# Attention tiles of 128 query rows across heads in place of 112 rows of one head

### What does this kernel compute?

```python
q_hk = (hidden_q @ Wq.T).reshape(Bv, Sv, H, K)
q_big = jnp.einsum('bshk,hkq->bshq', q_hk, w_kc_q)        # then rotary embedding
q_r = jnp.einsum('bshq,hqr->bhsr', q_big, W_qr)
k_r = jnp.einsum('bld,hdr->bhlr', kv_r, W_kr)
scores = jnp.einsum('bhsr,bhlr->bhsl', q_r, k_r)
attn = jax.nn.softmax(scores, axis=-1)
ctx_c = jnp.einsum('bhsl,bld->bhsd', attn, kv_r)          # keys shared by all heads
ctx_lat = jnp.einsum('bhsd,hkd->bhsk', ctx_c, w_kc_kv)
...
return ctx @ Wo.T
# x = x + tanh(g) * attention(layernorm(x)); then the feed-forward block
```

### Which lines change?

The 16 heads x 112 rows of a batch are seen as 1,792 columns and cut into 14 tiles of 128 (448 tiles in all), so that a tile can hold rows of two heads, or of two chunks. The query parts and the transposed probabilities become strips of two chunks (896 columns, seven tiles). Chunks of 448 columns stay the unit of the loads of queries, of the context matmuls and of their splits. Every engine's loop now goes tile by tile, and the helpers `chunk_begun`, `context_slot` and `q_begun` say at which tile a chunk's work is done; a table, `SENT`, says how many heads of the output projection have been issued after each tile. The rings have the same depths.

```diff
@@ -27,7 +27,10 @@
 NCH = B * CPB
 SR, PR, LE = 3, 6, L + 1
 CT, QS = 256, 5
-EVEN = NCH - 16
+TPB = H * S // P
+PAIR = TPB // 2
+NM = B * TPB
...
-    q_parts = sb("q_parts", [P, 2, 2, CH, S], F32R)
+    q_parts = sb("q_parts", [P, 2, 2 * CW], F32R)
     kv_parts = sb("kv_parts", [LP, 2, 2, LJ, DC], F32R)
     kvT_parts = sb("kvT_parts", [P, 2, 2, LE], F32R)
     zeros = sb("zeros", [P, 4])
-    neg_max = sb("neg_max", [S, CH])
-    r_sum = sb("r_sum", [S, 2, CH])
-    probs = sb("probs", [S, PR, L])
-    pT = sb("pT", [LP, 2, 2, LJ, CH, S], F32R)
+    neg_max = sb("neg_max", [P, LAG])
+    r_sum = sb("r_sum", [P, 2, LAG])
+    probs = sb("probs", [P, PR, L])
+    pT = sb("pT", [LP, 2, LJ, 2 * CW], F32R)
...
-        return bank[0:LP, 3 + m % 2, 0:LJ * S].rearrange("p (j s) -> p j s", j=LJ)
+        return bank[0:LP, 3 + m % 2, 0:LJ * P].rearrange("p (j s) -> p j s", j=LJ)
...
+    def tile_cols(m):
+        return slice(m % PAIR * P, m % PAIR * P + P)
+
+    def chunk_cols(k):
+        return slice(k % 2 * CW, k % 2 * CW + CW)
+
+    def first_tile(k):
+
+        return k * CW // P
+
+    def last_tile(k):
+
+        return ((k + 1) * CW - 1) // P
+
+    def chunk_begun(m):
+
+        found = [k for k in (m // PAIR * 2, m // PAIR * 2 + 1) if first_tile(k) == m]
+        return found[0] if found else None
+
+    def context_slot(k):
+
+        return last_tile(k) + LAG + 2
+
+    def context_at(m):
+
+        for k in range(max(0, m // PAIR * 2 - 4), min(NCH, m // PAIR * 2 + 2)):
+            if context_slot(k) == m:
+                return k
+        return None
+
+    def prepared(m):
+
+        b = m // TPB
+        return b + 1 if m < NM and b + 1 < B else None
+
+    def q_begun(m):
+
+        k = (m - LAG) // PAIR * 2 + 2 if m % PAIR == LAG else m // PAIR * 2 + 1
+        return k if 2 <= k < NCH and m % PAIR in (0, LAG) else None
+
+    WVO_SLOTS = (4, 7, 11, 14)
...
+    def sent_through(last):
+
+        counts, q, wanted = [], 0, 0
+        for m in range(last):
+            if m >= NM:
+                wanted += H
+            elif m >= OUT_LAG:
+                wanted += (1, 2, 0, 1, 2, 0, 1)[m % PAIR]
+                if m >= NM - PAIR * TPB and m % PAIR == 0:
+                    wanted += 1
+            to = min(wanted, NT * H)
+            while to < NT * H and context_slot(CPB * overwritten_at(to // H) + to % H // CH) <= m:
+                to += 1
+            while to > q and context_slot(CPB * whole_at((to - 1) // H) + (to - 1) % H // CH) + (3 if m < NM else 1) > m:
+                to -= 1
+            edge = (q // H + 1) * H
+            if q < edge < to and m < NM:
+                to = edge
+            q = max(q, to)
+            counts.append(q)
+        return counts
+
+    OUT_LAG = 25
+    NSLOT = NM + 18
+    SENT = sent_through(NSLOT)
+
+    def sent(m):
+        return SENT[m] if m >= 0 else 0
...
         q_rest(0)
+        q_rest(1)
         kv_rest(0)
-        for n in range(NCH):
-            if 1 <= n <= CPB:
-                c = n - 1
+        for m in range(NM):
+            if m in WVO_SLOTS:
+                c = WVO_SLOTS.index(m)
                 pool.dma_start(w["Wvo"][:, c * CH:(c + 1) * CH, :, :],
                                t["wvo"][c * CH:(c + 1) * CH].rearrange("h p k d -> p h k d")).then_inc(wvo_got[c], 16)
-            divide(4 * n)
-            divide(4 * n + 1)
-            if n + 1 < NCH:
-                q_rest(n + 1)
-            divide(4 * n + 2)
-            if n % CPB == 0 and prepared(n):
-                key_sines(nc.gpsimd, early, prepared(n))
-            if n % CPB == 1 and prepared(n):
-                key_cosines(nc.gpsimd, early, prepared(n))
-            if n % CPB == 2 and prepared(n):
-                kv_rest(prepared(n))
-            divide(4 * n + 3)
+            divide(m)
+            if q_begun(m + 1) is not None:
+                q_rest(q_begun(m + 1))
+            if m % TPB == 2 and prepared(m):
+                key_sines(nc.gpsimd, early, prepared(m))
+            if m % TPB == 5 and prepared(m):
+                key_cosines(nc.gpsimd, early, prepared(m))
+            if m % TPB == 9 and prepared(m):
+                kv_rest(prepared(m))
...
-        def score(n, u):
-            b, c = at(n)
-            m = CH * n + u
-            if u == 0:
-                pe.wait_ge(q_ready, n + 1)
-                if c == 0:
-                    pe.wait_ge(kvT_ready, b + 1)
+        def score(m):
+            if chunk_begun(m) is not None:
+                pe.wait_ge(q_ready, chunk_begun(m) + 1)
+            if m % TPB == 0:
+                pe.wait_ge(kvT_ready, m // TPB + 1)
             if m >= SR:
                 pe.wait_ge(raised, m - SR + 1)
-            k_high, k_low = (kvT_parts[:, b % 2, part, :] for part in range(2))
-            c_high, c_low = (q_parts[:, n % 2, part, u, :] for part in range(2))
+            k_high, k_low = (kvT_parts[:, m // TPB % 2, part, :] for part in range(2))
+            c_high, c_low = (q_parts[:, part, tile_cols(m)] for part in range(2))
             nc.tensor.matmul(score_out(m), c_high, k_high, start=True, stop=False)
             nc.tensor.matmul(score_out(m), c_high, k_low, start=False, stop=False)
             nc.tensor.matmul(score_out(m), c_low, k_high, start=False, stop=True).then_inc(scored, 1)
 
-        def turn_probs(n, u):
-            m = CH * n + u
+        def turn_probs(m):
             pe.wait_ge(scaled, m + 1)
             if m >= 2:
                 pe.wait_ge(p_low, m - 1)
             for j in range(LJ):
-                mm = nc.tensor.transpose(probs_out(m)[:, j, :], probs[:, m % PR, j * LP:(j + 1) * LP], ident[0:S, 0:S])
+                mm = nc.tensor.transpose(probs_out(m)[:, j, :], probs[:, m % PR, j * LP:(j + 1) * LP], ident[:, :])
             mm.then_inc(p_turned, 1)
 
-        def context(n):
-            b, c = at(n)
-            pe.wait_ge(p_low, CH * (n + 1))
+        def context(k):
+            b, c = k // CPB, k % CPB
+            pe.wait_ge(p_low, last_tile(k) + 1)
             if c == 0:
                 pe.wait_ge(kv_ready, b + 1)
-            if n >= 1:
-                pe.wait_ge(part_low, n)
+            if k >= 1:
...
-                p_h, p_l = (flat(pT[:, n % 2, part, j, :, :]) for part in range(2))
+                p_h, p_l = (pT[:, part, j, chunk_cols(k)] for part in range(2))
...
-        for n in range(NCH + 5):
-            for u in range(CH):
-                if n < NCH:
-                    score(n, u)
-                if 1 <= n <= NCH:
-                    turn_probs(n - 1, u)
-                if u == 1 and 2 <= n < NCH + 2:
-                    context(n - 2)
-                if u == 2:
-                    for q in range(sent(n - 1), halfway(n)):
-                        project_out(q)
-            if n % CPB == 2 and prepared(n):
-                turn_kv(prepared(n))
-            for q in range(halfway(n), sent(n)):
+        for m in range(NSLOT):
+            if m < NM:
+                score(m)
+            if LAG <= m < NM + LAG:
+                turn_probs(m - LAG)
+            if context_at(m) is not None:
+                context(context_at(m))
+            if m % TPB == 10 and prepared(m):
+                turn_kv(prepared(m))
+            for q in range(sent(m - 1), sent(m)):
...
+        def q_lead(k):
+            act.wait_ge(q_got[k % QS], 16 * (k // QS + 1))
+            if k >= 2:
+                act.wait_ge(scored, last_tile(k - 2) + 1)
+            nc.scalar.copy(q_parts[:, 0, chunk_cols(k)], flat(QC[:, k % QS, :, :])).then_inc(q_high, 1)
...
         q_lead(0)
         kvT_lead(0)
+        q_lead(1)
         kv_lead(0)
-        for n in range(NCH + 2):
-            for u in range(CH):
-                if 1 <= n <= NCH:
-                    p_lead(CH * (n - 1) + u)
-                if n < NCH:
-                    exponent(CH * n + u)
-                if u == 1:
-                    if n + 1 < NCH:
-                        q_lead(n + 1)
-                    if n >= 2:
-                        high(n - 2)
-            if n % CPB == 1 and prepared(n):
-                kv_lead(prepared(n))
-            if n % CPB == 2 and prepared(n):
-                kvT_lead(prepared(n))
+        for m in range(NSLOT):
+            if LAG <= m < NM + LAG:
+                p_lead(m - LAG)
+            if m < NM:
+                exponent(m)
+            if m < NM and q_begun(m) is not None:
+                q_lead(q_begun(m))
+            if context_at(m) is not None:
+                high(context_at(m))
+            if m % TPB == 8 and prepared(m):
+                kv_lead(prepared(m))
+            if m % TPB == 10 and prepared(m):
+                kvT_lead(prepared(m))
...
+        for m in range(NSLOT):
+            for i in range(sent(m - 2) // H, sent(m - 1) // H):
                 finish(i)
-            if now:
-                row_top(CH * n + 3)
-            if past:
-                p_rest(CH * (n - 1) + 3)
-            if now:
```

(176 more changed lines are left out.)

1 line of the change is left out of this document (removed).

### What does the profiler show before the change?

How to read it: one execution, slowest core, us unless ns; L and a number is a source line. 1 busy time by engine, 2 the same in 40 slices (tenths; PEclk the granted TensorE clock), 3 DMA queues, 4 the chain that set the end, 5 groups by cost and what they waited for, 6 DMA issues and landing times. The chain is left out here.

```text
span 2158.9 us, 34753 instructions
## 1 busy us (share of the span) xinstructions
PE 2071.6 (96%) x11091; PEld 1623.8 (75%) x11120; DVE 1573.6 (73%) x3435; ACT 1127.6 (52%) x2623; POOL 1684.8 (78%) x1400
## 2 busy tenths in 40 slices
PE   5999999999999999699999999999999999969998
PEld 4667676766777677589989999889999899945554
DVE  7887788787877777566766666667666766659885
ACT  3343223323222222566666666666666666659996
POOL 3446777777766665789899898898989898739998
PEclk9999999999999999899999999999999999989999
DMA  4211323333322211624211212111122112011221
GB/s 134 69 52 66 110 92 107 97 105 98 102 85 88 71 60 40 200 68 145 57 53 40 62 44 57 50 53 52 41 60 53 48 44 58 20 54 54 65 69 45
DMA packets 146182, 154.69 MB, mean 72 GB/s; under 512 B 85562, under 2 KB 116820, under 8 KB 145108
## 3 DMA queue, kind: packets, MB, share of 16 engines
q1 hardware_dynamic: 143892, 144.09, 22.2%
q0 software_dynamic: 2112, 8.39, 1.2%
HBM read 95.81 MB, written 56.63 MB: 71 GB/s over the span
## 5 line engine op out<-in xcount | busy, mean ns | idle before, releaser
L957 POOL TENSOR_SCALAR probs<-probs,r_sum 112x375 f32<-112x375 f32 x512 | 631.1, 1241 | 109.7 <-DVE r_sum L1139 109.4
L463 POOL TENSOR_TENSOR rope<-rope,rope_sin 128x448 f32<-128x448 f32 x384 | 449.9, 1187 | 298.5 <-DVE rope_sin L735 232.1
L1133 DVE TENSOR_REDUCE neg_max<-bank 112x1 f32<-112x375 f32 x512 | 278.2, 543 | 160.0 <-PE bank L1003 157.8
L1092 ACT CAST pT<-bank 125x336 fp32r<-125x336 f32 x512 | 225.8, 441 | 241.4 <-PE bank L1011 240.8
L1144 DVE TENSOR_TENSOR pT<-bank,pT 125x336 fp32r<-125x336 f32 x512 | 256.0, 500 | 98.0 <-ACT pT L1092 93.9
L1084 ACT ACTIVATE probs<-bank,neg_max 112x375 f32<-112x375 f32 x512 | 297.8, 582 | 41.9 <-DVE neg_max L1133 27.5
L732 DVE TENSOR_TENSOR rope<-bank,cos_q_sb 128x448 f32<-128x448 f32 x384 | 236.5, 616 | 60.7 <-PE bank L471 60.6
L1011 PE MATMUL bank<-ident,probs 112*125 112x112 f32 x1536 | 247.4, 270 | 2.7 <-DVE pT L1144 2.6
L1011 PEld LDWEIGHTS bank<-ident,probs 112*125 112x125 f32 x1536 | 241.0, 189 | 5.3 <-POOL probs L957 4.4
L610 ACT CAST q_high<-bank 128x448 fp32r<-128x448 f32 x128 | 68.0, 531 | 283.9 <-PE bank L471 283.7
L469 PE MATMUL bank<-xT,WqT 128*128 128x448 f32 x512 | 200.5, 392 | 13.4 <-DVE xT L678 7.0
(11 more groups left out here) (135 smaller groups left out, 4681.1 us busy)
## 6 DMA issues: line engine op xcount, KB each, us to landing
absorbed_scratch<-absorbed SPq DMA_DIRECT2D x128, 224.0 KB, 2.1
s_then_weights_then_keys<-absorbed_scratch SPq DMA_DIRECT2D x128, 224.0 KB, 2.8
s_then_weights_then_keys<-in_L_ffn_w SPq DMA_DIRECT2D x8, 1024.0 KB, 5.4
wvo_scratch<-wvo_parts SPq DMA_DIRECT2D x16, 512.0 KB, 2.9
Wvo<-wvo_scratch POOLq DMA_DIRECT2D x4, 2048.0 KB, 9.7
s_then_weights_then_keys<-in_x SPq DMA_DIRECT2D x32, 224.0 KB, 2.6
x_rows<-in_x SPq DMA_DIRECT2D x28, 256.0 KB, 4.4
x_scratch<-x_rows SPq DMA_DIRECT2D x28, 256.0 KB, 2.1
```

The lines of the kernel that those rows point to most:

```text
L463: nc.gpsimd.tensor_tensor(rope[:, v % RS, j, :], rope[:, v % RS, j, :], rope_sin[:, j, :], ALU.add).then_inc(summed, 1)
L957: nc.gpsimd.tensor_scalar(probs[:, m % PR, :], probs[:, m % PR, :], r_sum[:, 1, m % CH:m % CH + 1], None, ALU.mult).then_inc(scaled, 1)
L1092: nc.scalar.copy(pT[:, n % 2, 0, :, u, :], probs_out(m)).then_inc(p_high, 1)
L1133: nc.vector.tensor_reduce(neg_max[:, m % CH:m % CH + 1], score_in(m), AX.X, ALU.max, negate=True).then_inc(maxed, 1)
```

### How fast was the old version?

| what | value |
|---|---|
| time, median of 3 runs | 2161.45 us (2158.98 to 2162.46) |
| time of the profiled execution | 2160.73 us |
| its span | 2158.9 us |
| TensorE busy (matmul) | 2071.6 us, 96% |
| VectorE busy | 1573.6 us, 73% |
| ScalarE busy | 1127.6 us, 52% |
| GpSimd busy | 1684.8 us, 78% |
| DMA, mean over the span | 72 GB/s |

### Faster or slower?

The kernel now needs 2.4% less time.

The changed kernel takes 2108.24 us (median of 4 runs, 2106.53 to 2110.94) against 2161.09 us before (4 runs, 2158.98 to 2162.46): a ratio of 0.9758, 95% interval 0.9745 to 0.9771, or about 53 us less.

What follows compares the result with a forecast made beforehand. The prediction took TensorE (busy 198.7 of 200 us) to bound the attention stage. From 2161 us it subtracted 54 us for 64 fewer tiles and added 3 us for the new order: 2110 us, range 2101 to 2128.

Steps and rivals of the forecast that it cites:

- The main cause: TensorE's queue in the attention stage: 512 - 448 = 64 tiles fewer at 0.85 us each, 54 us saved.
- A tile's price does not grow with its rows: TensorE's scores stream 376 key columns either way; wider transposes cost next to nothing extra, or 22 us if proportional to width.
- TensorE stays the limit: Attention stage, per batch: GpSimd goes from about 28 us to 25.6, TensorE from 31 to 29.5.
- The 3 us taken off for the new order: Gain reduced 3 us: second query chunk split first at the start (1 to 2 us), few waits at tiles straddling chunks.
- The strongest way to end slower: Query strip refills behind GpSimd's division starve straddling scores: 128 refills cost 159 us, about 2266 us; held unlikely (slower: 0.04).

### Why was the prediction right, and where a part of it was not?

The prediction was 2110 us, in a range from 2101 to 2128; 2108.24 us was measured.

**The main cause.** The change removes 64 of 512 tiles from TensorE's queue, the engine that sets the pace of the attention stage, and a tile costs it the same 0.85 us at 128 rows as at 112. Measured with the order of work held equal, tiles of 112 rows took 2163.5 us and tiles of 128 rows 2108.2 us: 55.3 us, 0.86 us a tile, where the prediction had 54. At most 1 to 2 us of that are the granted clock at the start of the stage (0.88 and 0.90 from 870 to 940 us). The reverse test agrees: giving TensorE alone 64 tiles twice in the changed kernel brought 46 us back, with every other engine at the smaller load.

**A tile's price does not grow with its rows.** Predicted from the timeline before, seen in the one after: first score to second output matmul 1.08 us in both, score matmuls 0.17 us apart. The forecast left open that three transposes of 128 in place of 112 columns might cost 22 us in all; they cost about none (0.56 us to the second output matmul, 0.57 before). What grew on TensorE is the load of the query tile as weights, 175 to 188 ns. The Trainium skill, in "TensorE: Matmul & The Clock Gate", section "LDWEIGHTS (loading the stationary operand)", says that this load goes with the number of columns, P / 1.2 in ns, so by an estimate from it 13 ns more for 16 more; the trace agrees with the difference, while the durations are longer than the 93 and 107 ns of the formula. It did not reach the time: in the trace the load for a score starts together with the matmul ahead of it (at 1402.06 us, the matmul at 1402.05), and the scores still start every 0.17 us.

**TensorE stays the limit.** True: 199.2 of 200 us busy after, GpSimd down from 180.0 to 174.4. The forecast had GpSimd at 25.6 and TensorE at 29.5 us a batch after the change, and the stage's busy times over its 32 batches give 25.7 and 29.8 us. (From its own 31 us, less two tiles of 0.85 us, TensorE would have come to 29.3.) But the forecast gave GpSimd no part in the time before, and it had one. The waits of the trace before have 17.2 us in the stage in which TensorE's matmuls waited for GpSimd's split of a query chunk, 14.2 of them ahead of 1000 us, while the forecast read the shares from 1400 to 1600 us. With GpSimd's division cut to 192 of 375 columns in the kernel before, the time fell by 18.1 us and TensorE's idle time in the stage from 21.4 to 9.0 us. The change hardly collected that: its idle time is 19.1 us. And with TensorE's and GpSimd's work of 64 tiles cut together in the new order, GpSimd's share was 2.9 us.

**The 3 us taken off for the new order.** The size came out, the reasons given for it did not show, so in this term the sum had luck. With the new order but tiles of 112 rows the kernel took 2163.5 us against 2160.6 us, 2.9 us more. The prediction put this on splitting a second query chunk at the start and on tiles that straddle two chunks. But TensorE's matmuls waited less for split query chunks from 876 to 1000 us, before and then after the change:

```profile
PE bank L1001 <- POOL q_parts L952: 14.2, 7, 2.9
```

```profile
PE bank L1044 <- POOL q_parts L999: 9.1, 5, 2.5
```

From 1000 to 1728 us there was no such wait left (3.0 us before). At the end of the stage new waits for the low parts of the split context appear (3.1 us in all, up to 1.4 us each), where the kernel before had none. Waits as a whole do not make up the 3 us either: with the new order and 112 rows the stage was 3.9 us longer than before, and TensorE's idle time in it 20.6 us, against 21.4. What grew is its busy time, by 4.7 us with the same 5661 matmuls; where in them it lies is not shown.

**The strongest way to end slower,** a query strip refilled too late so that TensorE waits a division's time at each of 128 refills (2266 us), did not come: those waits shrank, as just said.

**What the expectations of the runs had wrong.** Cutting TensorE's work in 64 tiles to stubs (one matmul of 4 columns for the scores, one transpose of 4 rows for three) was meant to show most of the gain from the other side. It gave 10.5 us in the kernel before and 21.1 us in the new order, where 38 to 45 and 35 to 45 us were expected. One transpose of 4 rows costs TensorE 0.55 us with what surrounds it, as much as three of 112 (0.50 us), so a stubbed tile gives back only 0.37 us, 24 us in 64. That covers the new order. In the old order 13.5 of the 24 us did not arrive. TensorE's idle time rose by 4.8 us, and the granted clock from 870 to 940 us was 0.80 in place of 0.88, by estimate 5.6 us; the one of four executions that had a mean granted clock of 0.990 in place of 0.986 gained 18 us. The two parts may overlap, and some 3 us stay open. Open too is a part of the 9 us between the 55 us that 64 doubled tiles cost by the timeline and the 46 us measured: 5.5 us came out of TensorE's idle time, about 2 us may be the clock (0.93 in place of 0.90 from 870 to 940 us in the profiled execution), and the rest is not shown.

### What carries over to other kernels?

Where TensorE sets the pace, price a tile by the distance between the starts of its matmuls in the timeline, and ask which of its sizes that distance depends on; filling the side that is free (rows held as weights, 112 to 128) cuts the number of tiles at no price per tile. An engine that is 90% busy beside one that is 99% busy can still hold it up: the waits of the whole stage listed 17 us for it, most of them where the stage begins and outside the steady stretch, and cutting its work alone was worth 18 us. Before explaining the last few us of a difference, compare the granted clock of the same stretch in both traces. A stub that stands in for removed work has a price of its own, so read it from a timeline before setting a number on what its removal should bring.

### What did the runs show of the hardware?

- What transposes cost TensorE did not follow their size. Three of 112 or of 128 columns cost 0.33 to 0.34 us together; three more behind them 0.33 us; a single one of 4 by 4 between two other matmuls about 0.05 us more than the full three. A transpose's duration is 272 ns (median, 128 wide) while those in a row are 0.11 us apart. The Trainium skill ("TensorE: Matmul & The Clock Gate", section "Part 4: PE-mode transpose") has about 275 ns for one of 128x128 in bf16 in a kernel's context; the trace, in fp32, agrees.
- TensorE's busy time is built from durations (334 ns for a score) longer than the distance between starts (171 ns), so a wait of up to about 0.16 us leaves no idle time in the profile. The sums above are therefore made from starts, and from the length of the stage.
- The granted clock of TensorE fell below 1.00 where the stage begins and TensorE waits, in every kernel, and not by the same amount: from 870 to 940 us it was 0.80, 0.88, 0.90 and 0.93, with TensorE busy for 51.2 us (the stubs in the old order), 49.2 (before), 53.9 (after) and 57.0 us (GpSimd dividing half). From 940 to 1700 us it was 1.00 in all of them.
